# Attention state columns on GpSimd, text columns turned before the image columns, and the residual added on VectorE

### Which function is being tuned?

```python
h = concatenate([patches(x) @ W.T + b + pos_emb, txt], axis=1)   # 32 x (16 + 128) x 256
# attention (RWKV), on y = layernorm(h)
xm = y * time_mix + previous(y) * (1 - time_mix)
k = exp(minimum(xm @ Wk.T, 60)); kv = k * (xm @ Wv.T); r = xm @ Wr.T
wkv = first_w * kv + S_prev(kv)          # S[t] = decay * S[t-1] + kv[t]
wk  = eps + first_w * k + S_prev(k)
h = h + (sigmoid(r) * wkv / wk) @ Wo.T
# feed-forward, on z = layernorm(h); act_qdq rounds with ONE scale for a whole tensor
z = act_qdq(z)
up, gate = act_qdq(z @ q4(w_up).T), act_qdq(z @ q4(w_gate).T)
g2 = act_qdq(gate * fixed_qdq_u16(sigmoid(gate)))
h = h + act_qdq(g2 * up) @ q4(w_down).T  # q4: 4-bit weights, one scale per block of 32
```

### What does the change do?

The state columns (the first column of each text segment, which carries the image part's last state into the text) are copied by one GpSimd instruction for each text column instead of four small ones on VectorE. The first four columns are turned and mixed in the order 2, 3, 0, 1, with one more column of lead in the loop. The residual is added by VectorE as it reads Wo's sum from PSUM, instead of by TensorE's identity matmuls with ScalarE's copy. Rounding of the weights goes through an int16 tile instead of two additions of a constant; weight_steps for the second and third weight moves from turns 13 and 15 of VectorE's loop to the setup, and their weight_integers on GpSimd wait for x_scale. The last column's quotient is on VectorE, and TensorE has 24 more small matmuls in waits around the end of the attention part. The loads of all weights come ahead of the projections'. The diff, cut to its core:

```diff
-LN1_BATCHES = ((0, 2), (2, 6), (6, 12), (12, NCH))
-MAGIC = 1.5 * 2.0 ** 23
-
-WARM = (8, 12, 6, 7)
+LN1_BATCHES = ((0, 2), (2, 6), (6, 9), (9, 12), (12, NCH))
+
+WARM = (8, 8, 6, 7, 12)
...
-        am = [cut("BIG", SEGW) for _ in range(2)]
-        xm_all = [cut("BIG", CH * GSEQ * P) for _ in range(2)]
+        am = [cut("BIG", SEGW) for _ in range(4)]
+        xm_all = [cut("BIG", CH * GSEQ * P) for _ in range(3)]
...
-        ke = [cut("WORK", SEGW) for _ in range(2)]
-        kv = [cut("WORK", SEGW) for _ in range(2)]
-        Pd = [cut("WORK", SEGW) for _ in range(2)]
-        Pn = [cut("WORK", SEGW) for _ in range(2)]
-        wint = WORK[:, used["WORK"] - 4 * SEGW:used["WORK"] - 4 * SEGW + CH * HID]
+        states = [cut("WORK", 4 * SEGW) for _ in range(2)]
+        ke, kv, Pd, Pn = ([s[:, k * SEGW:(k + 1) * SEGW] for s in states] for k in range(4))
+        wint = cut("WORK", CH * HID // 2).bitcast(I16)
...
-            sp.dma_start(raw_ffn[0], wg).then_inc(S["ffn_in0"], 16)
             load_txt(0)
+            for n, weight in enumerate((wg, wu, wd)):
+                sp.dma_start(raw_ffn[n], weight).then_inc(S[f"ffn_in{n}"], 16)
             sp.dma_start(proj_all, proj).then_inc(S["attn_in"], 16)
             load_txt(1)
             load_txt(2)
-            sp.dma_start(raw_ffn[1], wu).then_inc(S["ffn_in1"], 16)
-            sp.dma_start(raw_ffn[2], wd).then_inc(S["ffn_in2"], 16)
...
             def weight_integers(n):
 
-                wb, wi = blocks(n)
+                wb = raw_ffn[n].rearrange("p (k b) -> p k b", b=BLK)
                 pool.wait_ge(S["wloc"], n + 1)
+                nc.gpsimd.tensor_tensor(wb, wb, by_block(brec, n), ALU.mult).then_inc(S["wratio"], 1)
+                pool.wait_ge(S["wratio"], n + 1)
                 if n:
                     pool.wait_ge(S["wdeq"], n)
-                nc.gpsimd.tensor_tensor(wi, wb, by_block(brec, n), ALU.mult).then_inc(S["wratio"], 1)
-                pool.wait_ge(S["wratio"], n + 1)
-                nc.gpsimd.tensor_scalar(wint, wint, MAGIC, -MAGIC, ALU.add, ALU.add).then_inc(S["wround"], 1)
-                pool.wait_ge(S["wround"], n + 1)
-                nc.gpsimd.tensor_scalar(wint, wint, WMAX, -WMAX - 1.0, ALU.min, ALU.max).then_inc(S["wint"], 1)
+                nc.gpsimd.tensor_scalar(wint, raw_ffn[n], WMAX, -WMAX - 1.0, ALU.min, ALU.max).then_inc(S["wint"], 1)
 
             def weight_products(n):
-                wb, wi = blocks(n)
-                pool.wait_ge(S["wint"], n + 1)
+                wb = raw_ffn[n].rearrange("p (k b) -> p k b", b=BLK)
+                pool.wait_ge(S["wint"], 2 * n + 1)
+                nc.gpsimd.tensor_copy(raw_ffn[n], wint).then_inc(S["wint"], 1)
+                pool.wait_ge(S["wint"], 2 * n + 2)
                 pool.wait_ge(S["wscale"], n + 1)
-                nc.gpsimd.tensor_tensor(wb, wi, by_block(bmax, n), ALU.mult).then_inc(S["wdeq"], 1)
+                nc.gpsimd.tensor_tensor(wb, wb, by_block(bmax, n), ALU.mult).then_inc(S["wdeq"], 1)
+
+            def seed(v):
+
+                s = states[v % 2].rearrange("p (t k w) -> p t k w", t=2, k=2)[:, :, :, 0:GSEQ * (NTXT + 1)]
+                s = s.rearrange("p t k (s x) -> p t k s x", x=NTXT + 1)[:, :, :, :, 0]
+                of = seeds[:, 0:2, v % CH, of_group(v)].unsqueeze(1).to_broadcast([P, 2, 2, GSEQ])
+                pool.wait_ge(S["seed_d"], min(v - 1, CH))
+                pool.wait_ge(S["seed_n"], min(v - 1, CH))
+                pool.wait_ge(S["pd"], v - 1)
+                pool.wait_ge(S["pn"], v - 1)
+                nc.gpsimd.tensor_copy(s, of).then_inc(S["seeded"], 1)
...
+            rsqrt_txt(0)
             weight_integers(0)
-            rsqrt_txt(0)
             rsqrt(1, 0, PX, ("ve_img", "rs_img"), 1)
+            mix(0)
+            mix(1)
+            rsqrt_txt(1)
             weight_products(0)
-            rsqrt_txt(1)
-            for v in range(-3, NV):
+            clamp(0)
+            mix(2)
+            mix(3)
+            for v in range(NV):
                 if v >= 1:
                     quotient(v - 1)
-                if v >= 0:
-                    denominator(v)
-                    numerator(v)
-                if 0 <= v + 1 < NV:
+                denominator(v)
+                numerator(v)
+                if v + 2 < NV:
+                    seed(v + 2)
+                if v + 1 < NV:
                     clamp(v + 1)
                 if v >= 3:
                     rsqrt_out(v - 3)
-                if v + 3 < NV:
-                    mix(v + 3)
-                if v == -1:
-                    rsqrt_txt(2)
-                if v == 3:
-                    rsqrt_txt(3)
-            quotient(NV - 1)
+                if v + 4 < NV:
+                    mix(v + 4)
+                if v in (0, 3, 7):
+                    rsqrt_txt({0: 2, 3: 3, 7: 4}[v])
             for c in range(NV - 3, NALL):
                 rsqrt_out(c)
+            pool.wait_ge(S["x_scale"], 1)
             for n in range(1, 3):
                 weight_integers(n)
                 weight_products(n)
...
-                        nc.tensor.matmul(PSUM[:, bank, s * C:(s + 1) * C], r, projT[3][:, ih, :], start=(ih == 0), stop=False)
-                    at = place(c) * 2 * C + s * C
-                    last = nc.tensor.matmul(PSUM[:, bank, s * C:(s + 1) * C], ident[:], XQ[:, at:at + C], start=False, stop=True)
+                        last = nc.tensor.matmul(PSUM[:, bank, s * C:(s + 1) * C], r, projT[3][:, ih, :], start=(ih == 0), stop=(ih == CH - 1))
...
+            t1(2)
+            t1(3)
             pe.wait_ge(S["wmax"], 1)
             nc.tensor.matmul(PSUM[:, O_BANK, P:P + 1], ones[0:1, :], wmax[:], start=True, stop=True).then_inc(S["wall"], 1)
-            for v in range(-3, NV):
-                if v == -1:
-                    pe.wait_ge(S["wscale"], 1)
-                    warm_up(WARM[1])
-                    pe.wait_ge(S["img_h"], PX)
-                    pe.wait_ge(S["attn_in"], 16)
-                if 0 <= v + 1 < NV:
+            t1(0)
+            t1(1)
+            pe.wait_ge(S["wscale"], 1)
+            warm_up(WARM[1])
+            pe.wait_ge(S["img_h"], PX)
+            pe.wait_ge(S["attn_in"], 16)
+            project_k(0)
+            project_v(0)
+            project_r(0)
+            for v in range(NV):
+                if v + 1 < NV:
                     project_k(v + 1)
-                if v + 3 < NV:
-                    t1(v + 3)
+                if v + 4 < NV:
+                    t1(v + 4)
...
+            pe.wait_ge(S["exp_k"], NV)
+            warm_up(WARM[4], ident, K_BANK)
             t2(NV - 5)
+            warm_up(WARM[4], ident, K_BANK)
...
-            def a4h(c):
-
-                act.wait_ge(S["o_psum"], c + 1)
-                if c >= 4:
-                    act.wait_ge(S["x2_ready"], SEQS * (c - 3))
-                    act.wait_ge(S[f"h2_out{c % 4}"], 16 * (c // 4))
-                nc.scalar.copy(h2[c % 4], PSUM[:, o_bank(c), :]).then_inc(S["h2_ready"], 1)
-
             def a4(c):
                 if c >= 2:
                     act.wait_ge(S["t2"], c - 1)
                     act.wait_ge(S["x2_max"], c - 1)
+                act.wait_ge(S["h2_ready"], c + 1)
...
+            def s4h(c):
+                dve.wait_ge(S["o_psum"], c + 1)
+                if c >= 4:
+                    dve.wait_ge(S["x2_ready"], SEQS * (c - 3))
+                    dve.wait_ge(S[f"h2_out{c % 4}"], 16 * (c // 4))
+                nc.vector.tensor_tensor(h2[c % 4], PSUM[:, o_bank(c), :], XQ[:, place(c) * 2 * C:(place(c) + 1) * 2 * C], ALU.add
+                                        ).then_inc(S["h2_ready"], 1)
...
-                nc.vector.tensor_copy(segments(totals, v)[:, 0:GSEQ:2, 0], seeds[:, kind, h, of_group(v)][:, 0:GSEQ:2])
...
-                    nc.vector.tensor_copy(segments(k, v)[:, :, 0], seeds[:, 0, v % CH, of_group(v)]).then_inc(S["ke_seed"], 1)
-                    dve.wait_ge(S["ke_seed"], v - 1)
+                    dve.wait_ge(S["seeded"], v - 1)
                 dve.wait_ge(S["ke_min"], v + 1)
-                if v == 0:
-                    dve.wait_ge(S["wdeq"], 1)
...
-                if not image(v):
-                    nc.vector.tensor_copy(segments(k, v)[:, :, 0], seeds[:, 1, v % CH, of_group(v)]).then_inc(S["kv_seed"], 1)
-                    dve.wait_ge(S["kv_seed"], v - 1)
...
+                if v == NV - 1:
+                    r = rw[v // CH % 2][v % CH]
+                    dve.wait_ge(S["num"], NV)
+                    dve.wait_ge(S["rec"], NV)
+                    nc.vector.tensor_tensor(r, r, z[v % 2], ALU.mult).then_inc(S["rw"], 1)
...
-            weight_steps(0)
             dve.wait_ge(S["txt_in0"], 16)
             text(*LN1_BATCHES[0])
             text_variance(0)
+            weight_steps(0)
+            text_means(0)
+            weight_steps(1)
...
+            weight_steps(2)
+            text_means(1)
...
+                if v >= 2:
+                    s4h(v - 2)
...
```

(106 more changed lines are left out.)

### Where does the old version spend its time?

One profiled execution on the slowest core, in us unless ns is written; L12 is line 12 of the kernel. 1 busy time (PEld: TensorE's weight loads), 2 busy tenths in 40 slices (PEclk: granted clock), 3 DMA queues, 4 the chain that ended last, 5 costly groups with the idle time before them and its releaser, 6 DMA issues.

```text
span 550.6 us, 7262 instructions
## 1 busy us (share of the span) xinstructions
PE 481.8 (87%) x2324; PEld 287.4 (52%) x2324; DVE 460.4 (84%) x688; ACT 333.4 (61%) x440; POOL 181.9 (33%) x169
## 2 busy tenths in 40 slices
PE   8576897999999797649999989999989897799997
PEld 6453454555655454534444444444434343688886
DVE  2578799999999999578999999999969999646462
ACT  2074565587877535334555489999768977443430
POOL 0867568778787564378300000000000000000000
PEclk8989899899999979758999999999999899799999
DMA  8900000001010000100000000000000001043433
GB/s 334 396 2 0 1 21 32 26 20 39 19 40 21 36 21 20 54 3 1 0 0 0 0 2 0 0 0 0 0 0 1 0 1 38 3 152 116 149 115 114
DMA packets 11872, 24.47 MB, mean 44 GB/s; under 512 B 1221, under 2 KB 5957, under 8 KB 11466
## 3 DMA queue, kind: packets, MB, share of 16 engines
q1 hardware_dynamic: 11552, 24.12, 11.9%
q10 hardware_dynamic: 298, 0.09, 0.1%
HBM read 14.77 MB, written 9.44 MB: 44 GB/s over the span
## 4 chain that ended last, share of the span: by engine, by line
PE 31%; DVE 22%; ACT 5%; issue 3%; POOL 1%; DVEq 0%; ACTq 0%; POOLq 0%
PE PSUM L615 15%; PE PSUM L691 13%; DVE gmax L1292 5%; DVE BIG L1302 5%; DVE gmax L1264 3%; DVE gmax L1259 2%; ACT WORK L960 1%; ACT WORK L964 1%; DVE WORK L1309 1%; PE PSUM L555 1%; ACT WORK L905 1%; PE PSUM L536 1%; DVE gmax L1366 1%; DVE amax L1206 1%; DVE nm L1055 1%
## 5 line engine op out<-in xcount | busy, mean ns | idle before, releaser
L615 PE MATMUL PSUM<-XQ,WT 128*128 (+1 forms) x936 | 206.3, 383 | 8.3 <-ACT WORK L964 4.6
L615 PEld LDWEIGHTS PSUM<-XQ,WT 128*128 128x128 f16 x936 | 91.8, 99 | 122.3 <-issue 8.9
L506 PE MATMUL PSUM<-BIG 128*128 128x512 f32 x216 | 106.0, 625 | 17.3 <-POOL BIG L397 17.3
L506 PEld LDWEIGHTS PSUM<-BIG 128*128 128x128 f32 x216 | 40.8, 199 | 58.9 <-issue 36.3
L691 PE MATMUL PSUM<-WT,XQ 128*128 128x256 f16 x648 | 71.4, 274 | 0.0
L691 PEld LDWEIGHTS PSUM<-WT,XQ 128*128 128x128 f16 x648 | 63.5, 98 | 7.8 <-issue 0.2
L457 POOL PARTITION_ALL_REDUCE tot<-amax x3 | 1.1, 357 | 199.4 <-DVE amax L1212 199.4
L1129 DVE RECIPROCAL BIG<-BIG 128x512 f32<-128x512 f32 x18 | 59.8, 3323 | 0.0
L874 ACT COPY BIG<-PSUM 128x512 f32 (+1 forms) x54 | 31.5, 584 | 34.3 <-PE PSUM L615 34.3
L989 ACT ACTIVATE WORK<-BIG,sc 128x1536 int16 (+1 forms) x17 | 26.7, 1573 | 33.5 <-DVE XQ L1403 33.5
L536 PE MATMUL PSUM<-BIG 128*128 128x256 f32 x144 | 39.8, 401 | 7.8 <-POOL BIG L424 7.8
(11 more groups left out here) (140 smaller groups left out, 775.8 us busy)
## 6 DMA issues: line engine op xcount, KB each, us to landing
h_scratch<-WORK SPq DMA_DIRECT2D x18, 256.0 KB, 2.0
XQ<-h_scratch SPq DMA_DIRECT2D x18, 256.0 KB, 2.6
out<-WORK SPq DMA_DIRECT2D x16, 256.0 KB, 2.2
XQ<-in_txt SPq DMA_DIRECT2D x1, 2560.0 KB, 19.3
BIG<-in_tokx SPq DMA_DIRECT2D x3, 768.0 KB, 6.8
BIG<-in_proj SPq DMA_DIRECT2D x1, 1024.0 KB, 11.9
XQ<-in_txt SPq DMA_DIRECT2D x1, 1024.0 KB, 13.8
BIG<-in_wg SPq DMA_DIRECT2D x1, 768.0 KB, 9.7
```

What stands on the lines that cost most here:

```text
L506: last = nc.tensor.matmul(PSUM[:, bank, :], projT[n][:, ih, oh * P:(oh + 1) * P], x[ih], start=(ih == 0), stop=(ih == CH - 1))
L615: last = nc.tensor.matmul(PSUM[:, m, :], wT[a][:, ih, m * P:(m + 1) * P], xq[:, bass.ds(j, 1), 2 * b:2 * b + 2, ih, :].rearrange("p j r t ...
```

### How fast was the old version?

| what | value |
|---|---|
| measured time, median of 3 | 553.56 us |
| time of the profiled execution | 552.41 us |
| span of the profile | 550.6 us |
| TensorE (PE) busy | 481.8 us, 87% |
| VectorE (DVE) busy | 460.4 us, 84% |
| ScalarE (ACT) busy | 333.4 us, 61% |
| GpSimd (POOL) busy | 181.9 us, 33% |
| mean granted TensorE clock | 0.944 |

### What did the forecast say?

The prediction took VectorE (busy 19.60 of 20 us) to set the attention loop's pace, TensorE close behind at 19.37. Its terms, 3 - 4 - 4 - 6 + 3 - 2 = -10 us, gave 543.5 us, between 537 and 551.

### Did it help?

Faster: a run takes 1.0% less time than it did.

The changed kernel takes 547.90 us (median of 7 runs, 547.14 to 549.19); the kernel before takes 554.11 us (7 runs, with the three above among them). The ratio is 0.9897, with a 95% interval of 0.9874 to 0.9920: 6.2 us or 1.0% faster, small but clear of the scatter.

The account below looks back on a forecast made before the run.

Parts of the forecast that it names:

- loses about 3 us: Attention loop: VectorE drops copies worth about 0.5 us per column, adds a 0.69 us sum; about 3 us lost over 17 columns.
- not what the loop waited for: Attention loop: removing the identity matmuls and ScalarE's copy was claimed to gain nothing, as the loop did not wait for them.
- The block maxima of the second and third weight, moved out of the loop: Loop to setup: 3.4 us of reductions and some 2 us of small steps, less about 1 us in setup; 4 us gained.
- The early stall: Start of attention: TensorE's 5.49 us wait for the mix of column 3 should go, worth about 4 us.
- 6 us from two tiny instructions: Attention's end: two VectorE instructions of 2.73 and 3.52 us fall to some 0.2 us without GpSimd's weight operation; about 6 us gained.
- 2 us from the rest: Attention's end: fewer matmuls in the last Wo, a quotient on the faster engine and a higher clock; about 2 us gained.
- The gate product's start: After x_scale: GpSimd's weight work meets the gate product's first casts; about one such operation, 3 us, given back.

### Why was the prediction right, and which steps of it missed?

The prediction was 543.5 us, within 537 to 551; measured were 547.9 us, against 554.1 before. Direction and range held. The sum was 4 us too optimistic, and three of its steps were wrong in size or place; errors of both signs partly cancelled in it.

**The main cause.** The gain of 6.2 us is what is left of two larger effects. With the residual alone put back on TensorE and ScalarE, the changed kernel took 535.5 us. So the rest of the change is worth 18.3 us against 553.8 us; in the profile of that kernel the setup is 4.9, the loop 7.5 and the tail 7.3 us shorter than before, and behind the scale over all tokens some 5 us are given back. Moving the residual to VectorE takes 12.4 us of that away. Moved alone in the kernel before, the residual cost 20.8 us (575.0 against 554.2 us).

**The loop: "loses about 3 us".** The reasoning was that VectorE sets the pace, loses copies of 0.5 us a turn and gains a sum of 0.69 us. That VectorE sets the pace was right. In the turns in which GpSimd also mixes, the copies' places were worth 0.67 us and the sum cost 0.58 us, start to start, so this alone would have made the loop slightly faster. The step that failed is a term that was missing: the two-element instruction that makes the negated means, which used to fall between two GpSimd instructions in these turns, now falls beside a running one and lasts until that ends, 1.18 us in place of 0.15 (over 14 turns 907 ns on average in place of 298). Such a turn went from 9.04 to 9.90 us. In the last turns, without mixes, the instruction had waited before the change as well, and a turn went only from 9.51 to 9.63 us. Placed later in the turn, the instruction was free in the last turns (8.87 us each), while in most of those with a mix it or its neighbour still waited; the kernel took 543.1 us. With the residual back on TensorE it took 0.15 us in a turn with a mix, such a turn took 8.75 us, and TensorE, busy for 19.99 of 20 us, became the limit; the last turns kept the wait (1.09 us) and their 9.6 us. Two smaller terms were missing too. VectorE, which now reads Wo's sum, has to wait for it when TensorE is late: in two turns TensorE waited 3.8 and 4.4 us for GpSimd, eight records of Wo then took 3.3 and 3.8 us in place of 2.0, and VectorE stood for 1.3 and 0.7 us. TensorE had such waits before as well (2.4 and 3.5 us), but then ScalarE read the sum, and VectorE waited for Wo in no turn. And the statistics of three blocks of text, about 1.1 us each, moved from the setup into the loop. The prediction held that the identity matmuls and ScalarE's copy were "not what the loop waited for", which held at 9.04 us a turn (TensorE sets the pace with them at 8.75 us); they were cheap there, and the sum on VectorE was not.

**The block maxima of the second and third weight, moved out of the loop: 4 us gained.** Right. Put back, they made the kernel 4.1 us slower.

**The early stall: 4 us gained.** The sum came out, but by luck, since the gain lies elsewhere. TensorE's wait of 5.49 us for the mix of column 3 is gone, but from the first column's reciprocal to the third's it took 22.70 us in place of 22.35, so nothing was gained there: TensorE now waits 5.33 us for ScalarE's layernorm rows a little later (until 57.60 us) and 3.57 us for GpSimd's product (until 62.28 us). The 4.8 us lie ahead of the first reciprocal, in the setup. There, statistics of three more blocks of text have moved into the loop, the image product ends 2.3 us earlier (18.12 in place of 20.39 us, at a granted clock of 1.00 in place of 0.90 from 10 to 20 us), and the image's reciprocal square root no longer waits behind GpSimd's weight work. How the 4.8 us divide among these was not tried alone, and single profiles scatter there: with the same setup and another place for the small instruction, or without the late small matmuls, the reciprocal started at 45.57 and 45.39 us.

**The tail: 6 us from two tiny instructions and 2 us from the rest.** The prediction held that two tiny VectorE instructions last as long as GpSimd's weight rounding beside them, and that they become short when it starts only at x_scale, the scale over all tokens. The stretch from the last big reciprocal to x_scale shrank by 9.6 us. Both instructions fell as said, from 2.73 and 3.52 us to 0.16 and 0.17. But with GpSimd's weight work left beside them the tail was only 3.2 us longer, since its longest operation, the 5.38 us rounding, is gone by another part of the change: the second instruction then waited 1.13 us in place of 3.52. Without the residual's matmuls 2.3 us, and with the small matmuls that hold the clock 1.9 us of the tail are gained; "2 us from the rest" was too small. The last column's quotient on VectorE was not tried alone.

**The gate product's start: 3 us given back.** Right: 2.63 us. GpSimd's weight work now delays the first cast and subtraction there. For the later start as a whole this means that nothing is left of it: without it the kernel took 546.3 us, not distinguishable from 547.9. The 24 small matmuls are likewise not seen in the time (547.85 us without them): the tail was 1.9 us longer and the part behind the first gate matmul 1.5 us shorter, in one profile each.

**What was not in the sum.** From the first gate matmul to the end the profile shows 2.1 us more. The granted clock of its first 8 us is 0.64 in place of 0.81, but the clock does not order the kernels: without the late small matmuls the part took 303.2 us at 0.77, with the residual back on TensorE 305.1 us at 0.82. The cause stays open.

### What carries over to other kernels?

When an engine sets the pace of a loop, price each move by what it adds to that engine start to start: a sum of 0.6 us that replaced cheap work on engines with a little room cost 12 us over 18 columns, about as much through the wait that it brought about as by itself. After moving work between VectorE and GpSimd, compare the lengths of VectorE's smallest instructions before and after; those that end together with a GpSimd instruction show a wait which is counted as busy time. Compare turns of the same kind: here those with and without a mix behaved differently. When an engine that was nearly full gets less work in a longer turn, check its granted clock where it now waits.

### What did the runs show of the hardware that was not expected?

- A VectorE instruction on 128x2 elements lasted 2.73 us beside a GpSimd instruction of 2.77 us, and 0.15 us without one. Their starts differ by 0.07 us, and both end together; such a wait is counted as busy time of VectorE.
- With the identity matmuls off TensorE and the sum on VectorE in the kernel before, TensorE waited 2.93 us for GpSimd in one turn; the next matmuls took 3.78 us in place of 1.88, the granted clock from 150 to 190 us was 0.87, and the delay came back to VectorE.
- The int16 path rounds and limits a weight in one GpSimd instruction of 1.47 us and a copy of 1.46 us, where two additions of a constant took 5.41 us and the limits 1.47 us.
